# Half tiles of a routed feed-forward: subtraction of w1's low half in two column parts, and another form of the last tile's gating and scatter-add

## The edit

Three things are changed, all of them for the half tiles.

- In the second and third half tile VectorE subtracts w1's low half in two parts by columns (512 of 1024 hidden columns, both chunks of D in one instruction) in place of two parts by chunks of D. Behind the first part come the sums of the half tile before for banks 0 and 1, behind the second part those of banks 2 and 3. `up` of these tiles starts when the first part is there, and waits for the second ahead of hidden chunk 4.
- The last half tile is gated on VectorE: it multiplies the row shift by the gates ahead of time, and then takes product and sum from the bank in one instruction. GpSimd's multiplication for that tile is gone.
- The last scatter-add is issued behind its waits directly, without the one-column addition on GpSimd (`wait_step`) that stands ahead of the others.

```diff
+            def add_gated(t, r):
+
+                pool.wait_ge(s_meta, 2 * t + 2)
+                pool.wait_ge(s_add, 16 * chunks(t))
+                pool.wait_ge(s_yg, chunks(t) + 1)
+                pool.indirect_dma_start(
+                    out=out_rows, out_offset=bass.IndirectOffsetOnAxis(ap=idt[:, r, 0, :], axis=0),
+                    in_=yg[:, r, 0, :], in_offset=None, bounds_check=last_token, oob_is_err=False,
+                    compute_op=ALU.add).then_inc(s_add, 16)
+
...
-            for t in range(ND, NT):
+            for t in range(ND, NT - 1):
                 add_rows(t, t % 2)
+            add_gated(NT - 1, (NT - 1) % 2)
             pool.wait_ge(s_add, 16 * chunks(NT))
...
+            def split_w1_half(t, r, half):
+
+                e = dve.value_load(table[0:1, 0, bass.ds(t, 1)], min_val=0, max_val=E - 1)
+                dve.wait_ge(s_w1hi, 2 * t + 2)
+                w = slice(half * H // 2, (half + 1) * H // 2)
+                v.tensor_tensor(w1lo[:, r, :, w], w1raw[:, bass.ds(e, 1), :, w].rearrange("p a c h -> p (a c) h"),
+                                w1hi[:, r, :, w].bitcast(F32), ALU.subtract).then_inc(s_w1lo, 1)
+
+            def gate_last(t, r):
+
+                e = dve.value_load(table[0:1, 0, bass.ds(t, 1)], min_val=0, max_val=E - 1)
+                dve.wait_ge(s_yg, chunks(t - 1) + 1)
+                v.tensor_scalar(yk[:, 0, :], kb[:, bass.ds(e, 1), :].rearrange("p a d -> p (a d)"), gt[:, r, 0, :], None,
+                                ALU.mult).then_inc(s_yk, 1)
+                dve.wait_ge(s_yk, chunks(t) + 1)
+                dve.wait_ge(s_f2, chunks(t) + 1)
+                v.scalar_tensor_tensor(yg[:, r, 0, :], ps[:, y_bank(t, 0), 0:D], gt[:, r, 0, :], yk[:, 0, :],
+                                       ALU.mult, ALU.add).then_inc(s_yg, 1)
+
...
                 split_x(second, second % 2)
-                split_w1(second, second % 2)
-                add_halves(first)
+                split_w1_half(second, second % 2, 0)
+                add_halves(first, (0, 1))
+                split_w1_half(second, second % 2, 1)
+                add_halves(first, (2, 3))
...
                 split_x(third, third % 2)
-                split_w1(third, third % 2)
-                add_halves(second)
+                split_w1_half(third, third % 2, 0)
+                add_halves(second, (0, 1))
+                split_w1_half(third, third % 2, 1)
+                add_halves(second, (2, 3))
...
                 pass_meta(third, third % 2)
-                shift_y(third)
+                dve.wait_ge(s_meta, 2 * third + 2)
+                gate_last(third, third % 2)
...
             def up(t, r, first=False):
                 pe.wait_ge(s_xlo, t + 1)
-                pe.wait_ge(s_w1lo, 2 * t + 2)
+                pe.wait_ge(s_w1lo, 2 * t + (1 if isinstance(t, int) and t > ND else 2))
...
+                    if h == HC // 2 and isinstance(t, int) and t > ND:
+                        pe.wait_ge(s_w1lo, 2 * t + 2)
```

## What the kernel has to compute

```python
x = x + _L0_xattn_ref(_layernorm(x), ctx_1024, ctx_1024, wq, wk, wv, wo)   # Fourier-correlation attention
x = x + _L0_ffn_ref(_layernorm(x), w1, b1, w2, b2, wr, br)

def _L0_ffn_ref(x, w1, b1, w2, b2, wr, br):          # B, S, D, H, E, K = 4, 512, 256, 1024, 4, 2
    xf = x.reshape(-1, D)
    logits = xf @ wr + br
    topk_vals, topk_idx = jax.lax.top_k(logits, K)
    gates = jax.nn.softmax(topk_vals, axis=-1)
    h = jax.nn.gelu(jnp.einsum('nd,edh->enh', xf, w1) + b1[:, None, :], approximate=False)
    y = jnp.einsum('enh,ehd->end', h, w2) + b2[:, None, :]
    c = jnp.einsum('eh,ehd->ed', jax.nn.gelu(b1, approximate=False), w2) + b2
    c_sum = c.sum(axis=0)
    yt = jnp.transpose(y, (1, 0, 2))
    y_sel = jnp.take_along_axis(yt, topk_idx[:, :, None], axis=1)
    c_sel = c[topk_idx]
    return jnp.einsum('nk,nkd->nd', gates, y_sel - c_sel + c_sum[None, None, :])
```

## The kernel as it stood

| what | value |
|---|---|
| median of 3 executions | 365.01 us (364.86 to 365.03) |
| the profiled execution's own time | 365.43 us |
| its span | 363.3 us |
| TensorE matmul busy | 339.0 us, 93% of the span |
| VectorE busy | 261.5 us, 72% |
| ScalarE busy | 217.6 us, 60% |
| GpSimd busy | 170.1 us, 47% |
| mean granted TensorE clock | 0.985 of full speed |

### Profiler output for the unedited kernel

How to read it: one execution, slowest core, us unless ns; L and a number is a source line. 1 busy time by engine, 2 the same in 40 slices (tenths; PEclk the granted TensorE clock), 3 DMA queues, 4 the chain that set the end, 5 groups by cost and what they waited for, 6 DMA issues and landing times.

```text
span 363.3 us, 8206 instructions
## 1 busy us (share of the span) xinstructions
PE 339.0 (93%) x2463; PEld 316.6 (87%) x2464; DVE 261.5 (72%) x661; ACT 217.6 (60%) x438; POOL 170.1 (47%) x213
## 2 busy tenths in 40 slices
PE   6899999999989889999999999999999999999970
PEld 6798778788767678999989999999999999999960
DVE  4956998889788868979976665566656665577950
ACT  1533677346334439998397678666866686656450
POOL 3451548517747056077655324542354235534751
PEclk9999999999999998999999999999999999999995
DMA  8992173155237343063263223312332133112210
GB/s 266 393 351 70 31 275 102 39 223 161 77 127 210 109 138 118 3 207 60 47 121 58 22 53 58 58 15 41 58 53 36 23 44 41 31 16 31 29 14 0
DMA packets 25820, 34.57 MB, mean 95 GB/s; under 512 B 2976, under 2 KB 22336, under 8 KB 25792
## 3 DMA queue, kind: packets, MB, share of 16 engines
q0 software_dynamic: 7664, 12.67, 16.8%
q1 hardware_dynamic: 13776, 17.35, 15.5%
q10 hardware_dynamic: 4352, 4.20, 3.6%
HBM read 22.04 MB, written 12.56 MB: 95 GB/s over the span
## 4 chain that ended last, share of the span: by engine, by line
PE 73%; DVE 11%; ACT 4%; issue 4%; POOL 3%; DMA 2%; DVEq 1%; ACTq 0%; POOLq 0%
PE banks L1473 8%; PE banks L1472 8%; PE banks L1474 8%; PE banks L1454 8%; PE banks L1455 8%; PE banks L1456 8%; PE banks L1261 6%; PE banks L1236 4%; PE banks L1286 3%; PE banks L1309 2%; PE banks L1430 2%; PE banks L1451 2%; PE banks L1452 2%; DVE w1lo L1029 1%; PE banks L1274 1%
## 5 line engine op out<-in xcount | busy, mean ns | idle before, releaser
L1472 PE MATMUL banks<-w2hi,hidden_hi 128*128 x280 | 78.9, 282 | 0.5 <-DVE hidden_lo L1016 0.3
L1473 PE MATMUL banks<-w2lo,hidden_hi 128*128 x280 | 79.1, 283 | 0.0
L1474 PE MATMUL banks<-w2hi,hidden_lo 128*128 x280 | 79.1, 282 | 0.0
L1454 PE MATMUL banks<-xhat_hi,w1hi 128*128 128x256 f32 x256 | 74.5, 291 | 2.6 <-DVE xhat_lo L996 1.3
L1016 DVE TENSOR_TENSOR hidden_lo<-hidden,hidden_hi 128x512 fp32r<-128x512 f32 (+1 forms) x76 | 48.4, 653 | 38.2 <-ACT hidden_hi L632 38.2
L1455 PE MATMUL banks<-xhat_lo,w1hi 128*128 128x256 f32 x256 | 72.9, 285 | 0.0
L1456 PE MATMUL banks<-xhat_hi,w1lo 128*128 128x256 f32 x256 | 72.9, 285 | 0.0
L476 POOL TENSOR_TENSOR y_gated<-y_shifted,gates_tile 128x256 f32<-128x256 f32 x35 | 32.5, 929 | 77.9 <-DVE y_shifted L1038 75.8
L485 POOL DMA_INDIRECT out<-y_gated,tokens_tile x35 | 57.6, 1647 | 15.7 <-issue 15.7
L645 ACT ACTIVATE hidden<-banks,b_tile 128x256 f32<-128x256 f32 x128 | 53.3, 467 | 17.6 <-PE banks L1456 11.4
L1472 PEld LDWEIGHTS banks<-w2hi,hidden_hi 128*128 128x128 f32 x280 | 53.2, 190 | 1.0 <-issue 1.0
(11 more groups left out here) (211 smaller groups left out, 644.0 us busy)
## 6 DMA issues: line engine op xcount, KB each, us to landing
rows_in<-rows_by_expert SPq DMA_DIRECT2D x16, 261.0 KB, 3.6
w1raw<-in_L_ffn_w POOLq DMA_DIRECT2D x4, 1024.0 KB, 7.7
w_stage<-in_L_ffn_w ACTq DMA_DIRECT2D x16, 256.0 KB, 3.3
x_ring<-in_x_mirrored SPq DMA_DIRECT2D x4, 512.0 KB, 8.2
ctx_ring<-in_ctx SPq DMA_DIRECT2D x4, 512.0 KB, 4.3
residual_ring<-in_x SPq DMA_DIRECT2D x4, 512.0 KB, 7.8
out<-residual_ring SPq DMA_DIRECT2D x4, 512.0 KB, 3.0
rows_by_expert<-blank_row SPq DMA_DIRECT2D x6, 261.0 KB, 4.7
```

The costliest lines, as they stand in the source:

```text
L1454: mm(dst, w1hi[:, r, c, w], xhi[:, r, c, :], start=(c == 0), stop=False)
L1472: mm(dst, hh, whi, start=(h == 0), stop=False)
L1473: mm(dst, hh, wlo, start=False, stop=False)
L1474: last = mm(dst, hl, whi, start=False, stop=(h == HC - 1))
```

## Measured

The kernel needs nearly the same time, 0.23% less.

| | median | runs |
|---|---|---|
| before | 365.23 us (364.86 to 366.05) | 22 |
| after | 364.37 us (364.10 to 365.24) | 22 |

The ratio is 0.9977 with a 95% interval of 0.9971 to 0.9983: 0.86 us less by the medians. The span went from 363.3 to 362.1 us. Part of that difference in the spans lies ahead of the change: VectorE begins with the w1 of the second half tile at 326.25 us before and at 325.98 us after. So two traces are compared here by the time from that instruction to the start of the last scatter-add. It was 354.21 - 326.25 = 27.96 us before and is 353.04 - 325.98 = 27.06 us after: 0.90 us less. The granted TensorE clock was 1.00 from 326 to 353 us in both traces, so none of this is a faster clock.

What follows compares the result with a forecast made beforehand. TensorE was taken to bound the last 40 us, with the scatter-add landing deciding the end. 0.62 (stall) + 0.55 (wait step) = 1.17, about 1.25 with ScalarE's earlier start: 365.01 - 1.25 = 363.76 us, range 363.1 to 364.5.

Steps and rivals of the forecast that it cites:

- the stall of TensorE: Third half tile's up product waits 0.62 us for both subtractions and the first sum; column parts remove this wait.
- the only gap of the last 40 us: TensorE runs the last 40 us without gaps except the 0.62 us wait ahead of the third half tile's up.
- third tile's own parts: First part and one sum in the third half tile end near 339.9, before TensorE is free at 340.9: 0.62 us off.
- everything behind it moves up by that: All work behind the closed wait in the third half tile comes 0.62 us earlier.
- removing the wait step: Ahead of the last scatter-add, 0.19 us step and 0.47 us issue: saves 0.19 to 0.66 us, taken as 0.55.
- the gating on VectorE saves nothing of its own: Last tile's gating ends at 353.28, the scatter-add before lands later at 353.43, so this gating saves almost nothing itself.
- ScalarE's earlier start: Earlier sums in the second half tile let ScalarE start sooner; a little extra, raising 1.17 to about 1.25 us.
- The slower outcome: Strided column form at half speed, 3 us per part; TensorE waits some 4 us more, near 369 us; slower chance 0.04.

Runs made afterwards that it cites:

- the longer step: Changed kernel with an addition of 128x256 elements on GpSimd put ahead of the last scatter-add in place of the one-column addition: 364.87 us, ratio 0.9990.

## Review

### Why the time came out in the range of the forecast, and which steps of the forecast did not hold

**The main cause.** The gain comes from subtracting w1's low half in two column parts in the second half tile. This let the sums of the first half tile begin half a subtraction earlier (at 327.39 in place of 329.20 us). ScalarE then came through that tile's GELU earlier and began the rounding of the third tile's w1 at 332.98 in place of 334.61 us, and VectorE followed with its subtractions at 336.14 in place of 337.76. The sums are about 1.5 us and the two later steps about 1.4 us earlier when the 0.27 us by which the traces differ ahead of the change are taken off. With that the 0.86 us that TensorE lost ahead of the third tile's `up` are gone. With the column parts in the second half tile alone, and the third tile and the tail as before, the kernel took 364.34 us against 365.20, ratio 0.9971 (0.9960 to 0.9982); the whole change took 364.37 against 365.23, ratio 0.9977 (0.9971 to 0.9983). By the traces, from the second tile's w1 to the start of the last scatter-add, the first saved 0.85 us and the second 0.90, so the third tile's parts and the new tail add hardly anything.

**That the stall of TensorE would go: right, but its size was too small.** The forecast put it at 0.62 us, the idle time that the profile lists ahead of the matmul. It was 0.86 us. The profile counts a matmul as 0.28 us long, while matmuls follow each other every 0.12 us; idle time is counted from the end of the last one, so the listed idle hides most of that overlap. By starts the distance was 0.90 us where 0.12 is usual, and the second matmul behind the stall came 0.08 us late too. The Trainium skill says in Perfetto Trace Analysis (Identifying the Most-Contended Engine) that matmul busy time is not a good measure of how close a kernel is to roofline, because pipelined TensorE instructions look smaller in the trace. In this trace the matmuls look larger, with 0.28 us of length against 0.12 us of spacing, and the cost of the stall was read from the spacing. The forecast also called this the only gap of the last 40 us; a second, of 0.33 us by the listing, stands ahead of a matmul of the last tile at 349.50 before and at 348.39 after, and so changes nothing.

**That the third tile's own parts would close it: wrong as the reason for the gain.** The forecast counted the stall from the third tile (first part and one sum over near 339.9, TensorE free at 340.9) and took the second tile's parts for a small extra. That sum was right as far as it went: with the parts in the third tile alone, TensorE did not stall. But the time stayed, 365.08 us against 365.20, ratio 0.9997 (0.9988 to 1.0006). The step that failed there is "everything behind it moves up by that"; in the changed kernel it held only because of the second tile's parts. The scatter-adds wait for one another, and by landings this chain had little slack. In the kernel before, that of the first half tile started at 345.55; with the 3.68 us to landing and the 0.79 us from there to the next start that were measured with the third tile's parts alone, the next could by this estimate have begun at 350.02 at the earliest, and it began at 350.67. So 0.65 us was all that this chain left to TensorE's 0.86. With the third tile's parts alone GpSimd also took 2.52 us in place of 1.59 to issue the scatter-add ahead, at 340.47, while VectorE subtracted the second part, and the first half tile's scatter-add started 0.39 us later, at 345.94. That left about 0.26 us, and the trace shows 0.23. The second tile's parts do both things: they close the stall, and they bring GpSimd's chain forward, because VectorE reaches the shift of the tile ahead earlier (333.52 after, 335.15 before).

**That removing the wait step, a one-column addition on GpSimd ahead of the last scatter-add, would save 0.55 us, and 0.19 at least: wrong.** It saved about 0.04 us: from the landing to the last scatter-add 0.78 us passed before and 0.74 us after. With the gating on VectorE and the step's removal alone the kernel took 365.00 us against 365.20, ratio 0.9993 (0.9985 to 1.0002), and its trace showed 0.03 us. With the step put back into the changed kernel the gain stayed, 364.25 us against 365.17. The forecast added up 0.19 us of step and 0.47 us of issue as if the second began when the first was over. In the runs, a scatter-add started about 0.65 us after the start of a step of 0.18 us, and 0.77 us after that of a step of 0.60 us, which fits the later of two times: some 0.65 us of preparation from the release of the wait on, and the end of the step plus 0.17 us. A step of 0.19 us lies wholly within the first. A step that took 0.99 us in the kernel before, from 339.82 on, was likewise followed by its scatter-add 0.17 us after its end, at 340.98. By the medians the longer step cost more (364.87 us against 364.25 with the short one), so this rule rests on the traces. What the 0.65 us are spent on, no run shows.

**That the gating on VectorE saves nothing of its own: right.** The gated rows were ready at 351.47 us, and the scatter-add ahead landed at 352.30. Before, the two stood at 353.28 and 353.43.

**The sum.** Forecast were 0.62 for the stall, 0.55 for the step and 0.08 for ScalarE's earlier start, 1.25 us; found were 0.86 for the stall and about 0.04 for the tail, 0.90 us by the trace and 0.86 us by the medians. ScalarE's earlier start is no term of its own: it is how the second tile's parts close the stall. The time of 364.37 us was forecast as 363.76, and it lay in the range of 363.1 to 364.5 partly by luck, since one term was too small and another too large.

**The slower outcome** (the column form at half the speed, 3 us for a part) did not come: a part took 1.46 to 1.49 us ahead of the sums and 1.21 us between them, where two instructions took 3.03 us before.

### What to carry to other kernels

Measure what a stall of TensorE costs by the starts of the matmuls around it, not by the listed idle time. When a stall is closed, look at once for the chain that comes next, here the scatter-adds that wait for each other's landings: what they leave is all that can be gained, and an edit further ahead that moves both chains can be worth more than one right at the stall (0.86 us against 0.12 here). Don't count a short instruction and the issue time behind it as two costs; compare the distance from the event that releases them to the start of the real work, in rows with a short and with a long one.

### What the runs showed of the hardware

GpSimd's instruction that issues a scatter-add took longer while VectorE subtracted. In the changed kernel, timelines of VectorE and GpSimd:

```profile
338.71 1.21 DVE L1048 TENSOR_TENSOR w1lo<-w1raw,w1hi 128x1024 fp32r<-128x1024 f32 x1
...
338.87 2.50 POOL L485 DMA_INDIRECT out<-y_gated,tokens_tile  x1 [0.47 <-issue]
```

Its median is 1.59 us. Here it took 2.50 us, and ended 1.45 us after the subtraction did, as if it had made little headway until then. In the second half tile it was the same: 2.51 us from 328.74, again ending 1.45 us after the subtraction. Its cause is read from these coincidences alone. In the kernel before, timeline of GpSimd, a wait step took 0.99 us in place of 0.19, until the subtraction was over:

```profile
339.82 0.99 POOL L484 TENSOR_TENSOR wait_step<-wait_step 128x1 f32<-128x1 f32 x1
```

The Trainium skill says in SBUF — State Buffer (Who interferes with whom) that a VectorE instruction with two inputs in SBUF contends with a GpSimd instruction that reads SBUF; the wait step's 0.99 us agrees with that. The same section says that a `tensor_tensor` was not seen to stall descriptor generation. Here the instruction that generates the descriptors of an indirect DMA, and that also has its row numbers in SBUF, took 0.91 us longer beside one; the measurement decides for this case. Which of the DMA's steps was held was not tried.
